# Expert matmuls laid between the dense halves, an 82-row second pass, and image 2 routed before the last convolution correction

## What was changed

Instead of `PLAN`, each expert has four parts; in each part TensorE does up of one dense half, then a piece of the expert's work, then down of the half before. `HALVES_BY` gives the number of parts of each expert that hold a half; eight halves follow the last expert. The slots' second pass takes rows 0 to 81 of a copy `XT2` (made by ScalarE) whose rows from 64 on are zero, so that the added weight rows multiply zeros. The down matmuls write to bank 4 in two pieces, and VectorE's work on an expert is cut in three. The ranks and picks of image 3 come ahead of the first expert's transposes. Image 2's gate stands ahead of the last correction of image 3, its ranks ahead of image 3's last scan, and VectorE does its `choose`, `weigh` and `place` around and ahead of image 3's output.

```diff
-PLAN = ((1, 2, 0), (2, 2, 2), (3, 2, 2), (4, 2, 2), (5, 2, 1), (6, 2, 2), (7, 2, 2))
+HALVES_BY = (2, 2, 3, 3, 3, 4, 4, 3)
+        XT2 = split[:, 2048 + 2 * CAP:2048 + 3 * CAP]
...
 # ScalarE
             row_hi(2)
+            route_exp(1)
             conv_out(B - 1)
-            route_exp(1)
...
+            def slots_hi_again(e):
+                act.wait_ge(S("hi8"), e + 1)
+                if e >= 1:
+                    act.wait_ge(S("up8_tail"), e)
+                A_(XT2[0:C, :], XT[0:C, e % 2, :].bitcast(F32), ACT.Copy).then_inc(S("hi8_again"), 1)
...
+            route_exp(2)
+            picks_in()
             slots_hi(0)
-            slots_relu(0)
-            route_exp(2)
-            slots_hi(1)
-            picks_in()
+            slots_hi_again(0)
+            for e in range(E2):
+                for part in range(4):
+                    if part < HALVES_BY[e]:
                         dense_hi(u)
+                    if part < 2:
+                        slots_relu(e, part)
+                    if part == 2:
+                        slots_relu_tail(e)
+                        if e + 1 < E2:
+                            slots_hi(e + 1)
+                    if part == 3 and e + 1 < E2:
+                        slots_hi_again(e + 1)
 # TensorE
                 if i == 3:
                     turned7(2)
+                if i == 3:
+                    gate_two(2)
                 correct(i, 2)
...
-            gate_two(2)
+            rank(1)
             last_scan(B - 1)
-            rank(1)
             turned7(3)
             gate_two(3)
...
+            def slots_up(e, half):
+                if half == 0:
+                    pe.wait_ge(S("xt8_ready"), e + 1)
+                    pe.wait_ge(S("hi8_again"), e + 1)
+                    if e >= 1:
+                        pe.wait_ge(S("hs_ready"), e)
+                cs = slice(e * HID + half * P, e * HID + (half + 1) * P)
+                mm(ps[:, 2 + half, :], w1s_h[:, cs], XT[:, e % 2, 0:512], start=True, stop=False)
+                mm(ps[:, 2 + half, :], w1s_l[0:C + 18, cs], XT2[0:C + 18, 0:512], start=False, stop=True).then_inc(S("up8_done"), 1)
...
+            pe.wait_ge(S("xt2_zero"), 1)
+            rank(2)
+            picks_turned()
+            slots_in(0)
+            pe.wait_ge(S("xa_ready"), 1)
+            for e in range(E2):
+                for part in range(4):
+                    if part < HALVES_BY[e]:
+                        dense_up(u)
+                        if u == 17:
+                            dense_fold(0)
+                    if part == 0:
+                        if e >= 1:
+                            slots_down(e - 1, (3, 4))
+                        slots_up(e, 0)
+                    if part == 1:
+                        slots_up(e, 1)
+                    if part == 2:
+                        slots_up_tail(e)
+                        if e + 1 < E2:
+                            slots_in(e + 1)
+                    if part == 3:
+                        slots_down(e, (0, 1, 2))
+                    if part < HALVES_BY[e]:
+                        if u >= 1:
+                            dense_down(u - 1)
                         u += 1
+            slots_down(E2 - 1, (3, 4))
             for u in range(u, HALVES):
-                dense(u)
+                dense_up(u)
+                dense_down(u - 1)
 # VectorE
             row_lo(2)
+            choose(1)
             conv_out(B - 1)
-            choose(1)
-            conv_sum(B - 1)
             weigh(1)
             place(1)
+            V_.memset(XT2[C:C + 32, :].bitcast(F32), 0.0).then_inc(S("xt2_zero"), 1)
+            conv_sum(B - 1)
             row_norm(3)
             row_lo(3)
...
             choose(2)
-            slots_lo(0)
             place(2)
             weigh(2)
-            slots_lo(1)
-            slots_scaled(0)
-            slots_out(0)
+            slots_lo(0)
+            for e in range(E2):
+                for part in range(4):
+                    if part < HALVES_BY[e]:
+                        if u == 17:
+                            dense_end(0)
                         dense_lo(u)
                         u += 1
+                    if part == 0 and e >= 1:
+                        slots_scaled(e - 1)
+                    if part == 1 and e >= 1:
+                        clean_first(YW[:, :, :], YS[:, :, :])
+                    if part == 2:
+                        if e >= 1:
                             slots_out(e - 1)
+                        if e + 1 < E2:
+                            slots_lo(e + 1)
+            slots_scaled(E2 - 1)
             for u in range(u, HALVES):
                 dense_lo(u)
+                if u == HALVES - 7:
+                    clean_first(YW[:, :, :], YS[:, :, :])
+                if u == HALVES - 6:
+                    slots_out(E2 - 1)
             dense_end(1)
```

More of the change, by code:

```diff
@@ L686, in slots_hi, with slots_relu, slots_relu_tail @@
                 A_(XT[0:C, e % 2, :], ps[0:C, 0:2, :].rearrange("p a n -> p (a n)")[:, 0:CAP], ACT.Copy).then_inc(S("hi8"), 1)
[L688 to L692, removed]
+            def slots_hi_again(e):
[3 more added lines that the diff above has]
+                A_(XT2[0:C, :], XT[0:C, e % 2, :].bitcast(F32), ACT.Copy).then_inc(S("hi8_again"), 1)
+            def slots_relu(e, half):
+                act.wait_ge(S("up8_done"), 2 * e + half + 1)
+                A_(HS[:, half, 0:512], ps[:, 2 + half, :], ACT.Relu, bias=bias_cols[:, B1S + 2 * e + half:B1S + 2 * e + half + 1])
+            def slots_relu_tail(e):
                 act.wait_ge(S("up8_tail"), e + 1)
                 for half in range(2):
-                    last = A_(HS[:, half, 512:CAP], ps[:, 4, half * P:(half + 1) * P], ACT.Relu, bias=b1[half])
+                    last = A_(HS[:, half, 512:CAP], ps[:, 4, half * P:(half + 1) * P], ACT.Relu, bias=bias_cols[:, B1S + 2 * e + half:B1S + 2 * e + half + 1])
                 last.then_inc(S("hs_ready"), 1)
@@ L727, in _ @@
                         u += 1
-                    if part == 0 and e + 1 < E2:
-                        slots_hi(e + 1)
+                    if part < 2:
[6 more added lines that the diff above has]
+                        slots_hi_again(e + 1)
             for u in range(u, HALVES):
@@ L1092, in slots_in @@
                 pe.wait_ge(S(f"xe_in{e % XB_N}"), 16 * (e // XB_N + 1))
-                if e >= 2:
-                    pe.wait_ge(S("yw_ready"), e - 1)
                 for r in range(EXP_TILES):
@@ L1097, in slots_in @@
                 last.then_inc(S("tr8_done"), 1)
-            def slots_up(e):
-                pe.wait_ge(S("xt8_ready"), e + 1)
-                if e >= 1:
-                    pe.wait_ge(S("hs_ready"), e)
-                for a, b_ in ((0, 512), (512, CAP)):
-                    for half in range(2):
[L1105 to L1120, removed]
+            def slots_up(e, half):
[7 more added lines that the diff above has]
+                mm(ps[:, 2 + half, :], w1s_l[0:C + 18, cs], XT2[0:C + 18, 0:512], start=False, stop=True).then_inc(S("up8_done"), 1)
@@ new lines, in slots_up_tail @@
+            def slots_up_tail(e):
+                if e >= 1:
+                    pe.wait_ge(S("yw_ready"), e)
+                for half in range(2):
+                    cs = slice(e * HID + half * P, e * HID + (half + 1) * P)
+                    dst = ps[:, 4, half * P:(half + 1) * P]
+                    mm(dst, w1s_h[:, cs], XT[:, e % 2, 512:CAP], start=True, stop=False)
+                    last = mm(dst, w1s_l[0:C + 18, cs], XT2[0:C + 18, 512:CAP], start=False, stop=True)
+                last.then_inc(S("up8_tail"), 1)
@@ L1122, in picks_turned, with slots_down @@
+            def slots_down(e, rs):
+                pe.wait_ge(S("hs_ready"), e + 1)
+                for r in rs:
+                    for half in range(2):
+                        last = mm(ps[:, 4, r * C:(r + 1) * C], HS[:, half, r * P:(r + 1) * P], w2s[:, e, half, :], start=half == 0, stop=half == 1)
+                last.then_inc(S("down8_part"), 1)
             def picks_turned():
@@ L1153, in dense_fold @@
                 last.then_inc(S("fold_done"), 1)
[L1155 to L1166, removed]
             pe.wait_ge(S("dense_rows"), 1)
             pe.wait_ge(S("w2s_split"), 2)
-            u = 0
[L1170 to L1173, removed]
-                        dense(u)
-                        u += 1
[L1176 to L1180, removed]
+            pe.wait_ge(S("xt2_zero"), 1)
[3 more added lines that the diff above has]
+            pe.wait_ge(S("xa_ready"), 1)
+            u = 0
+            for e in range(E2):
[19 more added lines that the diff above has]
+                            dense_down(u - 1)
+                        u += 1
+            slots_down(E2 - 1, (3, 4))
             for u in range(u, HALVES):
-                dense(u)
+                dense_up(u)
+                dense_down(u - 1)
             dense_down(HALVES - 1)
```

(27 more changed lines are left out.)

## What the kernel has to compute

```python
t = tokens(x)                                # x after the convolution layer
h = layernorm(t)
probs = softmax(h @ gate_w + gate_b)         # T = 4096 tokens, E = 8 experts
idx = argmax(probs); prb = probs[idx]
C = ceil(1.25 * T / E)                       # 640 slots per expert
pos = running count of each token in its expert - 1
buf[idx, pos] = h, dropped where pos >= C
hmid = relu(buf @ w1 + b1)                   # 64 -> 256
ybuf = hmid @ w2 + b2                        # 256 -> 64
t = t + nan_to_num(ybuf[idx, min(pos, C-1)] * (prb * (pos < C)))
```

## The kernel as it stood

| | before |
|---|---|
| time, median of 3 runs | 568.0 us (567.23 to 568.7) |
| the profiled execution | 565.7 us |
| its span in the profile | 563.6 us |
| PE busy | 448.2 us (80%) |
| DVE busy | 347.6 us (62%) |
| ACT busy | 190.8 us (34%) |
| POOL busy | 190.3 us (34%) |

### Its profile

The page is one execution under the profiler, slowest core; times in us unless marked ns, Lnnn a source line. Parts: engine busy times, 40 slices in busy tenths (PEclk is TensorE's granted clock), DMA queues, the critical chain, the costliest instruction groups (busy, mean ns, idle before and its releaser), DMA issues.

```text
span 563.6 us, 6378 instructions
## 1 busy us (share of the span) xinstructions
PE 448.2 (80%) x2159; PEld 350.3 (62%) x2159; DVE 347.6 (62%) x999; ACT 190.8 (34%) x320; POOL 190.3 (34%) x224
## 2 busy tenths in 40 slices
PE   1459776579578999999948899999742889899874
PEld 1357425559477988989826567777542647566652
DVE  8995484487788456687761755658552233556653
ACT  0433243244233244444411252425302232434422
POOL 6602000146669001010059903030774030454342
PEclk9999997859755599999969989999555555998987
DMA  4521000000093000000000000000103000111000
GB/s 95 112 50 40 0 0 2 0 2 0 2 178 50 1 1 1 1 1 1 1 1 1 0 1 19 1 19 16 42 26 105 9 10 15 26 39 27 11 14 16
DMA packets 32127, 13.17 MB, mean 23 GB/s; under 512 B 18530, under 2 KB 31397, under 8 KB 32094
## 3 DMA queue, kind: packets, MB, share of 16 engines
q1 hardware_dynamic: 30048, 11.06, 10.1%
q0 software_dynamic: 2048, 1.72, 1.0%
HBM read 7.34 MB, written 6.62 MB: 25 GB/s over the span
## 4 chain that ended last, share of the span: by engine, by line
PE 60%; DVE 21%; POOL 6%; issue 6%; ACT 4%; DMA 1%; POOLq 0%; DVEq 0%; SPq 0%; ACTq 0%
PE ps L913 11%; PE ps L986 6%; PE ps L1119 4%; PE ps L999 4%; PE ps L936 4%; POOL expert_in L501 3%; PE ps L937 3%; PE ps L882 3%; PE ps L1108 2%; PE ps L768 2%; PE ps L1107 2%; DVE Z L1215 2%; DVE KT L1215 2%; POOL RS L389 2%; DVE ZR L1667 2%
## 5 line engine op out<-in xcount | busy, mean ns | idle before, releaser
L913 PEld LDWEIGHTS ps<-w2e,KT 128*128 128x128 f32 x512 | 75.0, 211 | 9.9 <-issue 3.3
L913 PE MATMUL ps<-w2e,KT 128*128 128x64 f32 x512 | 71.5, 288 | 2.6 <-ACT KT L610 2.6
L387 POOL TENSOR_SCALAR VE<-MV 128x8 f32<-128x8 f32 x24 | 4.9, 206 | 198.3 <-DVE MV L1205 135.6
L516 POOL DMA_INDIRECT out_x<-G,V x40 | 39.5, 988 | 83.5 <-DVE G L1663 73.7
L610 ACT ACTIVATE KT<-ps,bias_cols 128x512 f32<-128x512 f32 x64 | 43.8, 687 | 57.7 <-PE ps L937 57.7
L389 POOL TENSOR_TENSOR RS<-VE,neg_half 128x8 f32<-128x8 f32 (+1 forms) x20 | 38.2, 1909 | 1.7
L1667 DVE SCALAR_TENSOR_TENSOR ZR<-ps,ZRm 128x512 fp32r<-128x512 f32 x32 | 21.9, 689 | 26.1 <-ACT ZRm L706 25.8
L999 PE MATMUL ps<-split,cq_h 96*128 96x512 f32 x72 | 31.8, 441 | 3.7 <-ACT split L636 3.2
L936 PE MATMUL ps<-split,w1e_h 128*128 128x512 f32 x64 | 33.9, 530 | 0.0
L986 PE MATMUL ps<-split,cp_h 128*128 128x512 f32 x72 | 31.9, 443 | 0.0
L999 PE MATMUL ps<-split,cq_l 96*128 96x512 f32 x72 | 31.2, 434 | 0.0
(11 more groups left out here) (342 smaller groups left out, 1039.6 us busy)
## 6 DMA issues: line engine op xcount, KB each, us to landing
expert_in<-blank_row SPq DMA_DIRECT2D x1, 2600.0 KB, 19.5
V<-expert_in SPq DMA_DIRECT2D x8, 325.0 KB, 3.1
X<-in_x SPq DMA_DIRECT2D x4, 256.0 KB, 4.1
raw<-in_L_ffn_w SPq DMA_DIRECT2D x4, 256.0 KB, 3.9
out_x<-V SPq DMA_DIRECT2D x3, 256.0 KB, 2.6
out_x<-G,V POOLq DMA_INDIRECT x40, 2.1
w2s<-in_L_ffn_w SPq DMA_DIRECT2D x1, 512.0 KB
raw<-in_L_ffn_W SPq DMA_DIRECT2D x2, 256.0 KB, 4.3
```

The lines of the kernel that those rows point to most:

```text
L516: pool.indirect_dma_start(out_rows, bass.IndirectOffsetOnAxis(ap=XE[:, e % XB_N, r, C:C + 1].bitcast(U32), axis=0), YE[:, e, r, :], None, ...
L913: last = mm(ps[:, 2 * half + q // 2, col:col + C], HE[:, g % 2, q * P:(q + 1) * P], w2e[:, e, :], start=True, stop=True)
```

## Expected

Over the last 130 us TensorE was taken to end nearly every wait, by its work, short waits for ScalarE and VectorE, and the lower clock. Sum: 568 - 10 - 5 - 8 - 6 + 1 = 540 us, range 529 to 552.

## On the chip

Run time went down by 7.6%.

| | before | after |
|---|---|---|
| time, median of 10 runs each | 567.7 us (562.2 to 573.6) | 525.3 us (521.0 to 535.9) |
| ratio, 95% interval | | 0.924 (0.919 to 0.929) |
| the profiled execution | 565.7 us | 523.6 us |
| its span | 563.6 us | 521.7 us |
| first expert's transposes start, to the end of the span | 129.1 us | 86.0 us |

The account below looks back on a forecast made before the run.

Parts of the forecast that it names:

- the four sources: In the last 130 us: 82-row pass 10 us, ranks and picks moved 5 us, order 8 us, clock 6 us.
- the term for the clock: Lower clock level up to about 480 us; TensorE idles less, so the rise comes about 12 us sooner, worth 6 us.
- the one for the order: Expert stage: pieces between up and down cover most of 2.2 us of waits per expert; 1.3 us over six, 8 us.
- The 82-row pass, 10 us: Slots' second pass: each expert loses 0.7 us on wide, about 0.4 us on narrow matmuls, near twice at lower clock.
- The ranks and picks ahead of the landing, 5 us: Image 3's ranks, the picks' transposes and their copy move into the wait before the first expert's rows land, about 5 us.
- Routing image 2 earlier, nothing gained, 0.7 us lost: GpSimd is busy scattering, so no gain; image 3's statistics come late, the last eight rows' scatter perhaps 0.7 us later.

## Afterwards

### Why the time fell by more than forecast

The direction was right, and three of the four sources were borne out; the time missed the range because the term for the clock was far too small, and the one for the order somewhat. The main cause of the 42 us is that the fine order and the 82-row pass together bring TensorE's clock to its upper level (2.4 GHz) at 445 us in place of 480 us. Neither does it alone: with the fine order and 64 rows the kernel took 562.9 us (544.9 at the fastest) and the clock rose at 521 us, with 82 rows in the old order 554.6 us and 469 us, with both 525.3 us and 445 us; the kernel before, timed beside the first two, took 566.8 us. Each rise is read from one traced execution.

*The clock, said to rise 12 us sooner and to be worth 6 us.* This step failed. It rose 34.6 us sooner. At the upper level an expert with three dense halves takes 7.10 us, at the lower 12.76 us, so 35 us spent at the lower level are about 19.5 us of work at the upper one. Before, TensorE worked for 29.9 of these 34.6 us, so by this estimate the term is 13 to 15 us and not 6. The forecast also left out that the clock before falls three more times, at 510, 538 and 548 us, for 10.2 us in all, and after not once until 516.7 us: at the same price another 4.5 us. That makes about 18 us for the clock where 6 were forecast, and accounts for most of the 15 us between forecast and result. The forecast knew that fewer gaps would help, and overlooked that the 64-row matmuls were themselves part of what kept the clock down. With 64 rows put back in experts 0 to 2 alone, the clock rose at 485.6 us and the kernel took 548.2 us, 23 us more (some 6 us of it, by estimate, a second fall of the clock at 502.7 us); with 64 rows put back in experts 3 to 7 alone, the clock rose at 443.0 us and the kernel took 528.6 us. Five experts with the slow pass behind the rise cost 3 us, three ahead of it 23 us. That the 64-row matmuls delay the rise is shown by this pair; how they do it stays open, as the clock rose only 13 us behind the last of them with TensorE listed as busy throughout.

The Trainium skill, page "TensorE: Matmul & The Clock Gate", section "What's actually happening", says that "the default state is throttled, and activity releases the throttle". The traces agree in the direction: the granted clock is 0.50 from 430 to 434 us before, where TensorE does nothing, and rises behind matmuls. They add a warning: with 64 rows in all experts TensorE is listed as busy for 5.00 of 5.00 us in every such window from 445 to 520 us, and the granted clock stays at 0.50 through all of it. Listed busy time alone did not lift the clock here.

*The 82-row pass, 10 us.* Right. The next matmul follows after 0.23 us where it was 0.42 us, and one expert costs 1.1 us less at the upper level, 9 us for eight. The Trainium skill's page "TensorEngine Tiling (Array Packing)", section "Key Properties", says that a change of tiling mode drains TensorE. In the section "Available Configurations", the same page of the Trainium skill lists 64 rows as a mode beside 128. The traces agree, if these 64-row matmuls count as a mode of their own, which no run here shows directly: a matmul of 64 rows is followed after 0.72 us at the lower clock where one of 82 or 128 rows is followed after 0.43 us, and no wait is named. Rows that multiply zeros thus made the matmul cheaper.

*The order, 1.3 us per expert, 8 us.* Right in kind, too small. Before, one expert with four halves took 11.36 us at the upper level; less one half (four matmuls, 0.94 us) that is 10.4 us with three. In the fine order, with 64 rows for this expert too, it is 8.24 us, so the order is worth about 2.2 us per expert (an estimate, since the one half is subtracted at the price of its matmuls). The waits for VectorE's low parts fell from 9.9 to 3.8 us. The forecast took 1.3 of 2.2 us of gaps per expert away and left the rest to VectorE's load; hardly any were left, for the expert with three halves takes 7.10 us, where the forecast's 8 us of work for four halves make about 7 us for three. Of the six waits that remain, five are in the eight last halves, which have hardly any expert work between.

*The ranks and picks ahead of the landing, 5 us.* Open. Put back behind the first transposes, they gave 527.7 us against 525.3 us, within the spread of both kernels; in the old order, moving them ahead gave 553.6 against 554.6 us, with single executions 10 us apart. But where the first expert's rows land varies too, from 433 to 440 us in the traces. From the first transposes to the end of the span the traces differ by 5.1 us in the fine order (91.1 and 86.0 us) and by 4.6 us in the old one (117.2 and 112.6 us). That agrees with the forecast, on one trace of each kernel. A limit that an earlier start meets sooner is in the trace: twice, for 1.6 us in all, TensorE waits for expert rows whose buffers GpSimd's output scatters free too late.

*Routing image 2 earlier, nothing gained, 0.7 us lost.* The delay is there and does no harm: GpSimd issued the first sixteen scatters without a break in both, and the last eight start 24.2 us behind the first one where it was 23.2 us, since GpSimd now waits 1.46 us for image 3's statistics. But the first one also started 1.2 us sooner, so the last one was issued at 428.89 us where it was 429.11 us. The landing came 1.1 us later all the same, as the chain has 3.55 us for the last scatter's transfer where it had 2.15 us; over the other traces it comes 5.3 to 6.9 us behind the last issue. Image 2's routing wasn't undone in a run of its own.

By these estimates the pass (9 us), the order (13 us for six experts) and the clock (13 to 15 us for the rise, 4.5 us for the later falls) make about 40 of the 42 us. The terms overlap, as each price depends on the clock, so the sum is no proof that nothing else is in it.

### What to carry to other kernels

Price a change that makes TensorE denser at both levels of the clock, and ask when the clock will rise: here the moment of the rise was worth more than the matmuls saved. Look for matmuls with 64 rows among ones with 128; their cost shows in no wait, only in the distances between starts, and padding to 82 rows with zeros removed it. Two parts that alone bring 4 and 12 us by the medians can bring 42 us together, so undoing one part tells what it is worth in the company of the others, and not its share.

### What the runs showed of the hardware

- A 64-row matmul of 512 columns between 128-row ones: 0.72 us to the next start at the lower clock and 0.42 us at the upper one, against 0.43 and 0.23 us with 82 rows.
- The clock can stay at its lower level for 76 us of matmuls without a listed gap, when some of them have 64 rows and the rest 82 or 128; with 82 and 128 rows alone in the same order it rose 9 us behind the first transposes.
- A risen clock is soon lost again: with 30 idle matmuls, in two groups, ahead of the first expert it was at the upper level at 434 us and back at the lower one at 440 us, behind 5 us in which TensorE worked for 0.83 us.
